# Two attention score loops: low-order product padded to 128 rows, maxima cut as columns and taken a batch ahead, q and k split in the projection stages

**Profile.** How to read it: one execution, slowest core, us unless ns; L and a number is a source line. 1 busy time by engine, 2 the same in 40 slices (tenths; PEclk the granted TensorE clock), 3 DMA queues, 4 the chain that set the end, 5 groups by cost and what they waited for, 6 DMA issues and landing times. The chain is left out here.

```text
span 3754.9 us, 36742 instructions
## 1 busy us (share of the span) xinstructions
PE 2069.3 (55%) x8953; PEld 1306.1 (35%) x8953; DVE 2065.8 (55%) x5611; ACT 836.5 (22%) x2002; POOL 649.7 (17%) x773
## 2 busy tenths in 40 slices
PE   3446999839543477883327632232232484378770
PEld 3423444416322254531314322222222242156660
DVE  7942333233377243334223499999999715545662
ACT  1132222215111222231104211111111252123320
POOL 0001111020314100001340100000000000771607
PEclk9985555569655688786758766666666696789985
DMA  5415332221001755203231250000000011144432
GB/s 213 185 43 89 55 60 39 59 71 40 18 20 30 119 86 81 50 21 102 82 48 51 74 218 0 0 0 0 0 0 1 0 34 49 47 138 120 138 98 61
DMA packets 282670, 238.54 MB, mean 64 GB/s; under 512 B 67499, under 2 KB 259144, under 8 KB 280190
## 3 DMA queue, kind: packets, MB, share of 16 engines
q1 hardware_dynamic: 266110, 207.74, 21.8%
q0 software_dynamic: 13824, 26.43, 2.7%
q10 hardware_dynamic: 2560, 2.37, 0.5%
HBM read 146.78 MB, written 83.23 MB: 61 GB/s over the span
## 5 line engine op out<-in xcount | busy, mean ns | idle before, releaser
L1132 DVE TENSOR_REDUCE a_peak<-a_pS 96x2 f32<-96x384 f32 x256 | 132.1, 551 | 321.4 <-PE a_pS L962 168.2
L1005 PE MATMUL a_pO<-a_prob,a_vrow 96*32 96x192 f32 x1024 | 294.8, 443 | 1.8
L1081 ACT ACTIVATE a_prob<-a_pT 96x384 f32<-96x384 f32 x256 | 123.8, 484 | 459.1 <-PE a_pT L994 459.1
L1977 PE MATMUL f3b_up<-f_w_up,f3b_xt 128*128 x540 | 183.9, 424 | 37.8 <-DVE f3b_xt L2030 28.0
L994 PE MATMUL a_pT<-a_qt,a_kt 19*96 19x192 bf16 (+1 forms) x512 | 163.9, 338 | 0.0
L1005 PEld LDWEIGHTS a_pO<-a_prob,a_vrow 96*32 96x32 f32 x1024 | 114.8, 138 | 106.4 <-issue 24.2
L3531 POOL TENSOR_TENSOR hT<-f_y,hT 128x128 f32 (+1 forms) x24 | 10.9, 454 | 814.4 <-ACT f_y L3656 814.4
L2036 DVE TENSOR_TENSOR f3b_hidden<-f3b_up,f3b_first 128x128 f32<-128x128 f32 x270 | 78.7, 291 | 122.6 <-ACT f3b_first L2015 120.9
L3683 DVE MATCH_REPLACE8 f_sel_proc<-f_top,f_sel_proc 128x256 f32<-128x256 f32 x360 | 144.4, 408 | 0.0
L2015 ACT ACTIVATE f3b_first<-f3b_up 128x128 f32<-128x128 f32 x270 | 75.0, 278 | 305.9 <-PE f3b_up L1977 302.8
L1160 DVE COPY a_o<-a_pO 64x192 f32<-64x192 f32 x128 | 44.5, 348 | 176.6 <-PE a_pO L1005 175.3
(11 more groups left out here) (580 smaller groups left out, 5554.1 us busy)
## 6 DMA issues: line engine op xcount, KB each, us to landing
tok_xin<-in_x_dram SPq DMA_DIRECT2D x16, 2048.0 KB
f_xs<-zeros SPq DMA_DIRECT2D x43, 512.0 KB, 4.7
f3b_x<-f_xs SPq DMA_DIRECT2D x270, 64.0 KB
f_ys<-f3b_y SPq DMA_DIRECT2D x270, 64.0 KB
parts<-a_split SPq DMA_DIRECT2D x32, 288.0 KB
a_final<-scratch SPq DMA_DIRECT2D x80, 96.0 KB, 2.0
a_qA<-parts SPq DMA_DIRECT2D x64, 96.0 KB, 3.9
scratch<-a_o SPq DMA_DIRECT2D x128, 48.0 KB, 1.9
```

Source lines behind the costliest of these rows:

```text
L1005: last = pe.matmul(to, vrow[:, n % 2, half, h, :], prob[:, h % 2, half, :], start=(half == 0), stop=(half == 1))
L1081: act.activation(prob[:, h % 2, :, :], pT[:, h % 2, 0:2 * T].rearrange("p (a t) -> p a t", a=2), ACT.Exp, scale=scale).then_inc(exp_done, 1)
L1132: dve.tensor_reduce(peak[:, n % 2, :, h], pS[:, h % 2, 0:2 * T].rearrange("p (a t) -> p a t", a=2), AX, ALU.max).then_inc(max_done, 1)
L1977: pe.matmul(up[:, b % 2, 0:2 * F], xt[:, b % 2, :], w_up[:, :, :, :].rearrange("p e k f -> p (e k f)")[:, bass.ds(e * (2 * F), 2 * F)], st ...
```

**Timings so far.**

| what | us |
|---|---|
| median of 3 runs (range) | 3765.08 (3757.62 to 3765.31) |
| the profiled execution's own time | 3756.76 |
| its span in the trace | 3754.9 |
| PE busy in the span | 2069.3 (55%) |
| DVE busy | 2065.8 (55%) |
| ACT busy | 836.5 (22%) |
| POOL busy | 649.7 (17%) |

**Task.**

```python
def _L0_attn_ref(x, W_qkv, b_qkv):
    q, k, v = jnp.split(x @ W_qkv + b_qkv, 3, axis=-1)
    scale = 1.0 / math.sqrt(math.sqrt(ch))                 # ch = 16
    qh = (q * scale).reshape(B * H, L, ch)                 # kh alike
    w = jax.nn.softmax(jnp.einsum('btc,bsc->bts', qh, kh), axis=-1)
    return jnp.einsum('bts,bsc->btc', w, v.reshape(B * H, L, ch)).reshape(B, L, -1)
...
def _lsh_attention(qk, v, rot):                            # second attention, per head, in chunks of 32 sorted by a hash
...
    bk = look_one_back(bq / jnp.maximum(nrm, 1e-12))       # this chunk and the one before
    dots = jnp.einsum('bcie,bcje->bcij', bq, bk) * D ** (-0.5)
    dots = jnp.where(self_mask, SELF_ATTN_VALUE, dots)     # -50000 for the token itself
    bo = jnp.einsum('bcij,bcje->bcie', jax.nn.softmax(dots, axis=-1), bvv)
```

**Modification.** The splits of q and k into bf16 parts leave `attend`: the first attention's are made in a new projection stage, `project_split`, and the second's in `project_split` (q) and in `unit_keys` (k), which is unrolled and gets the same cast, subtract, cast, subtract and store. In the first attention the low-order tiles `qt` and `kt` get 128 rows: `qt` is zero beyond its 19 rows and `kt` is 1.0; their data rows are copied by GpSimd from the stacked tiles and not loaded once more; groups of stacked tiles go from two batches to four. The first batch is loaded alone, the other three of its group after it. The maxima are negated and split into three bf16 parts on VectorE while they are columns, turned by one bf16 matmul with the identity to 24 rows, evacuated by one copy and stored by one DMA (two in the second attention) in place of three (six). Half of the score products and maxima of a batch are taken a batch earlier. The second attention's masks are built on VectorE for the one buffer and on GpSimd for the other.

```diff
...
-def attend(nc, R, tag, q, k, dst, scale, groups=None, self_value=None, own=None):
+def attend(nc, R, tag, dst, scale, groups=None, self_value=None, own=None):
 
     SLOT = T // HEADS
     local = groups is None
-    GROUP = 2 if local else 4
+    GROUP = 4
     W = GROUP * T
     GROUPS = B // GROUP
-    HW = 2 * T
-    SPLITS = N // HW
     RING = 3
-    MAX_AT, LOW_AT, ROWS = (HD, 0, HD + 3) if local else (HALF + 7, HALF + 10, HALF + 10 + HD)
+    MAX_AT, LOW_AT, ROWS = (HD, 0, P) if local else (HALF + 7, HALF + 10, HALF + 10 + HD)
     SIDES = 2
...
         peak = sb("peak", [HALF, 2, 2, HEADS])
-        neg = sb("neg", [HEADS, 2, T])
-        neg_rest = sb("neg_rest", [HEADS, T])
-        neg_parts = sb("neg_parts", [HEADS, 2, 3, T], BF16)
+        peak_parts, peak_rest = sb("peak_parts", [HALF, 2, 2, 3, HEADS], BF16), sb("peak_rest", [HALF, 2, HEADS])
+        neg_parts = sb("neg_parts", [3 * HEADS, 2, T], BF16)
         prob = sb("prob", [HALF, 2, 2, T])
...
+        def load_a(eng, which, first, count):
+
+            g, at = first // GROUP, T * (first % GROUP)
             for n, term in enumerate(TERMS):
-                src = parts[which, term[j], :, W * g:W * g + W].rearrange(heads, d=HD)
-                eng.dma_start(tile[g % 2][HD * n:HD * n + HD, :, :], src).then_inc(a_loaded[g % 2], 16)
+                src = parts[which, term[which], :, T * first:T * (first + count)].rearrange(heads, d=HD)
+                eng.dma_start((qA, kA)[which][g % 2][HD * n:HD * n + HD, :, at:at + T * count], src).then_inc(
+                    a_first if first + count < GROUP else a_loaded[g % 2], 16)
+
+        def a_ready(eng, n):
+
+            if n == 0:
+                eng.wait_ge(a_first, 256)
+            else:
+                eng.wait_ge(a_loaded[n // GROUP % 2], 256 * (n // GROUP // 2 + 1))
...
+        def build(eng, u):
+
+            ident, minus = R.bf["ident"][0:HALF, 0:HALF], R.bf["neg_diag"][0:HALF, 0:HALF]
+
+            def same(t):
+                eng.tensor_copy(t[0:HALF, :, :].rearrange("p h (a t) -> p (h a) t", a=2),
+                                ident.unsqueeze(1).to_broadcast([HALF, 2 * HEADS, HALF]))
+
+            def own_half(t):
+                for half in range(2):
+                    mine, other = (slice(HALF * a, HALF * a + HALF) for a in (half, 1 - half))
+                    eng.tensor_copy(t[0:HALF, half, :, mine], minus.unsqueeze(1).to_broadcast([HALF, HEADS, HALF]))
+                    last = eng.memset(t[0:HALF, half, :, other], 0.0)
+                return last
+
+            eng.memset(qs[u][HALF:ROWS, :, :], 0.0)
+            eng.memset(ks[u][HALF:ROWS, :, :, :], 0.0)
+            same(qs[u])
+            own_half(ks[u]).then_inc(s_built[u], 1)
+            eng.memset(kt[u][HALF:ROWS, :, :], 1.0)
+            same(kt[u])
+            own_half(qt[u]).then_inc(t_built[u], 1)
...
-                sp.wait_ge(neg_split, n + 1)
-                for part in range(3):
-                    src = neg_parts[:, u, part, :]
-                    if local:
-                        to = qt[u][MAX_AT + part:MAX_AT + part + 1, :, :]
-                        sp.dma_start(to, src).then_inc(max_stored[u], 16)
-                    else:
-                        for half in range(2):
-                            to = qt[u][MAX_AT + part:MAX_AT + part + 1, half, :, :]
-                            sp.dma_start(to, src).then_inc(max_stored[u], 16)
+                sp.wait_ge(neg_ready, n + 1)
+                src = neg_parts[:, u, :]
+                if local:
+                    sp.dma_start(qt[u][MAX_AT:MAX_AT + 3, :, :], src).then_inc(max_stored[u], 16)
+                else:
+                    for half in range(2):
+                        sp.dma_start(qt[u][MAX_AT:MAX_AT + 3, half, :, :], src).then_inc(max_stored[u], 16)
...
-            store_split(0)
-            store_split(1)
-            group_stored(sp, 0)
-            load_a(sp, 0, 0)
+            load_a(sp, 0, 0, 1)
             load_s(0)
             load_v(0)
             load_t(0)
+            load_a(sp, 0, 1, GROUP - 1)
             load_s(1)
             load_v(1)
-            for g in range(2, SPLITS):
-                store_split(g)
-            if local:
-                group_stored(sp, 1)
-                load_a(sp, 1, 0)
-                load_a(sp, 1, 1)
             store_max(0)
+            load_s(2)
             for n in range(B):
+                if n + 2 < B:
+                    load_v(n + 2)
+                if n >= 2:
+                    load_final(n - 2)
                 if n + 1 < B:
                     load_t(n + 1)
-                if n + 2 < B:
+                if n >= 1 and n + 2 < B:
                     load_s(n + 2)
-                    load_v(n + 2)
+                if n + 1 < B:
+                    store_max(n + 1)
                 if n >= 1:
                     store_out(n - 1)
-                if n >= 2:
-                    load_final(n - 2)
-                ahead = n // GROUP + (2 if local else 1)
+                ahead = n // GROUP + 1
                 if n % GROUP < 2 and ahead < GROUPS:
                     if local:
-                        sp.wait_ge(copied, 2 * GROUP * (ahead - 1))
+                        need(sp, copied, 2 * GROUP * (ahead - 1))
+                        for u in range(2):
+                            need(sp, t_built[u], GROUP // 2 * (ahead - 1))
                     else:
                         need(sp, shifted_ready, HEADS * GROUP * (ahead - 1))
-                    group_stored(sp, ahead)
-                    load_a(sp, ahead, n % GROUP)
-                if n + 1 < B:
-                    store_max(n + 1)
+                    load_a(sp, n % GROUP, GROUP * ahead, GROUP)
...
+            def place_low(n):
+
+                u, at = n % 2, T * (n % GROUP)
+                a_ready(pool, n)
+                need(pool, shifted_ready, HEADS * (n - 1))
+                for t, whole, term in ((qt, qA, 6), (kt, kA, 2)):
+                    rows = whole[n // GROUP % 2][HD * term:HD * term + HD, :, at:at + T]
+                    last = pool.tensor_copy(by_position(t[u][0:HD, :, :]), by_slot(rows))
+                last.then_inc(t_built[u], 1)
+
             if local:
-                for u in range(2):
-                    last = pool.memset(kt[u][:, :, :], 1.0)
-                last.then_inc(ones_placed, 1)
-                pool.wait_ge(ones_placed, 1)
+                pool.wait_ge(rows_set, 4)
+                for n in range(B):
+                    place_low(n)
             else:
-                ident, minus = R.bf["ident"][0:HALF, 0:HALF], R.bf["neg_diag"][0:HALF, 0:HALF]
-                tall, wide = [HALF, 2 * HEADS, HALF], [HALF, HEADS, HALF]
-
-                def same(t):
-                    pool.tensor_copy(t[0:HALF, :, :].rearrange("p h (a t) -> p (h a) t", a=2),
-                                     ident.unsqueeze(1).to_broadcast(tall))
-
-                def own_half(t):
-                    for half in range(2):
-                        mine, other = (slice(HALF * a, HALF * a + HALF) for a in (half, 1 - half))
-                        pool.tensor_copy(t[0:HALF, half, :, mine], minus.unsqueeze(1).to_broadcast(wide))
-                        last = pool.memset(t[0:HALF, half, :, other], 0.0)
-                    return last
-
-                for u in range(2):
-                    pool.memset(qs[u][HALF:ROWS, :, :], 0.0)
-                    pool.memset(ks[u][HALF:ROWS, :, :, :], 0.0)
-                    same(qs[u])
-                    own_half(ks[u]).then_inc(s_built[u], 1)
-                    pool.memset(kt[u][HALF:ROWS, :, :], 1.0)
-                    same(kt[u])
-                    own_half(qt[u]).then_inc(t_built[u], 1)
-
-            def place_low(n):
-
-                u = n % 2
-                pool.wait_ge(t_loaded[u], 32 * (n // 2 + 1))
-                need(pool, shifted_ready, HEADS * (n - 1))
-                for which, t in enumerate((qt, kt)):
-                    last = pool.tensor_copy(by_position(t[u][0:HD, :, :]), by_slot(low_in[u][:, which, :, :]))
-                last.then_inc(t_built[u], 1)
-
-            chain = Chain(pool, pool_order)
-            for n in range(B):
-                u = n % 2
-                if local:
-                    place_low(n)
-                pool.wait_ge(neg_ready, 2 * n + 2)
-                if n > 0:
-                    pool.wait_ge(neg_split, n)
-                need(pool, max_stored[u], (48 if local else 96) * (n // 2))
-                chain(pool.tensor_tensor(neg_rest[:, :], neg[:, u, :], neg_parts[:, u, 0, :], ALU.subtract))
-                chain(pool.tensor_copy(neg_parts[:, u, 1, :], neg_rest[:, :]))
-                pool.tensor_tensor(neg_parts[:, u, 2, :], neg_rest[:, :], neg_parts[:, u, 1, :], ALU.subtract).then_inc(
-                    neg_split, 1)
+                build(pool, 1)
...
-                if local:
-                    pe.wait_ge(max_done, HEADS * n + HEADS)
-                else:
```

(180 more changed lines are left out.)

119 lines of the change are left out of this document (59 added, 60 removed).

**Forecast.** It took TensorE, at half clock (0.50), to bound the first attention's loop, with PE idle before the loops and waiting in the second. 187 + 30 + 45 + 45 = 307 us off 3765 gave 3460 us, range 3385 to 3580.

**Effect.** New time over old: 0.9319, so faster.

The changed kernel takes 3505.49 us (median of 4 executions, 3501.53 to 3520.77) against 3765.19 us before (also 4 executions, 3757.62 to 3771.0): a ratio of 0.9319 with a 95% interval of 0.9285 to 0.9352, 260 us less.

A forecast was written before the change was run, and what follows sets the result against it.

The forecast's parts named there:

- First loop: First attention's batch loop: clock rises from 0.50 to about 0.9 or more, about 412 us becomes about 226, 187 us less.
- The reason given, that the padded products fill the array as densely as the second attention's: First attention's loop: 19 rows made 128 feed the array at least as densely as the second attention's, lifting the clock.
- The first set-up: Before the first attention's loop, where PE stands idle: splitting moves into the projections, 30 us less.
- net of longer projections: Both stretches before the loops: the 30 us and 45 us savings were claimed with longer projections already taken off.
- The second set-up: Before the second attention's loop, PE mostly idle during splits and mask building: splitting moves into the projections, 45 us less.
- The second loop: Second attention's loop: of 67.7 us in 15 PE waits ahead of L992, one per batch, about 45 us recovered.
- a batch ahead: Second attention's loop: maxima taken a batch earlier, one of the reasons given for recovering about 45 us of waits.
- The way to the other side: Zero rows do not lift the clock, first loop stays at 412 us, other savings eaten, near 3780 us; slower 0.03.
- The sum: Whole kernel: 187 + 30 + 45 + 45 = 307 us less, from 3765 to about 3460 us.

**Why the prediction was right, and where its reasons were not.**

**The main cause.** In the first attention's loop TensorE computes each block of scores a second time, with the maximum taken off, by a pair of products (the shifted products): one over 128 rows, and a low-order one over only 19. Padding the two tiles of the low-order one to 128 rows, alone, brought the kernel before from 3762 to 3578 us, 184 of the 260 us of the full change; taking only the padding out of the changed kernel brought it from 3505 to 3685 us. In the traces the loop goes from 405 us at a granted clock of 0.50 (1.2 GHz) to 239 us at a mean of 0.88.

**First loop, forecast 187 us, measured 167 us** (172 us by the run that takes the padding out). The forecast scaled the loop by the clock alone, from 0.50 to the 0.91 of one 20 us slice of the second attention's loop, whose mean was 0.82. The clock came out at 0.88, and the size was nearly right, but in part by luck: two effects make it up, and one was left out. At the same 0.50 a batch takes 26.26 us with 19 rows and 22.02 us with 72, because shifted products start every 0.16 us instead of 0.32 us: an estimated 68 us over the loop. The other 104 us go with the clock; a batch takes 12.90 us when it is at 1.00 (2.4 GHz). What the forecast left out on the other side ate up much of the first effect: the loop does not reach 16 x 12.90 = 206 us since it starts at 0.50, fell back on the way (0.58 from 360 to 380 us) and waits while the stacked tiles of the next four batches are loaded (the group loads; TensorE busy 14.46 of 20 us at a DMA share of 1.07).

**The reason given, that the padded products fill the array as densely as the second attention's, failed.** Filling the tiles to 64 rows left the kernel at 3690 us, as slow as 19, with 0.32 us between products and a clock of 0.50; 72 rows gave 0.16 us, and 96 rows the whole gain (3520 us). The step lies between 64 and 72 rows, and up to 64 density buys nothing. With 19 and 64 rows a weight load of 0.15 us begins 0.17 us after the last one has ended, so loads and products take turns; with 72 and 128 rows the loads follow each other without a gap and lie under the running product. The Trainium skill, "TensorEngine Tiling (Array Packing)", under "Available Configurations" and "Key Properties", has row tilings of 32, 64 and 128 rows, and says that changing the tiling mode drains TensorE; the place of the step and the exposed loads agree with this, though no row of the trace names the mode. It can also be read off the second attention before the change: at the start of its loop its 122-row products and their 128-row partners started every 0.16 us at 0.50. Why the clock stays at 0.50 while loads and products take turns is only shown as going together. Above the step density may still matter to the clock: with 72 rows, in the one execution taken, it fell in two group loads as it does with 128, but came back only after some 37 us (24 us at most with 128) and the second time not at all, with 130 us of the loop left. This stays open.

**The first set-up, forecast 30 us less, measured 3 us less.** The step that failed is "net of longer projections". The splits did leave the set-up, which is 23 us shorter from the projection's end to the loop, but the projection with its splits is 19 us longer. It is paced by the stores of its parts: ScalarE's first cast of each 512-column piece (L701) waits for the store of the piece two before it. And the second cast of the piece between (L705) comes behind that wait in ScalarE's order, so that piece's own store (L668) is issued only when the other has landed: there are two store buffers, but one store at a time. In the changed kernel:

```profile
263.67 0.62 ACT L701 CAST a_qkv_split<-a_q 128x512 bf16<-128x512 f32 x1 [2.37 <-DMA parts<-a_qkv_split]
...
264.71 1.13 ACT L705 CAST a_qkv_split<-a_qkv_rest 128x512 bf16<-128x512 f32 x2
...
266.24 0.96 SPq L668 DMA_DIRECT2D parts<-a_qkv_split  x2
...
269.96 0.62 ACT L701 CAST a_qkv_split<-a_q 128x512 bf16<-128x512 f32 x1 [2.38 <-DMA parts<-a_qkv_split]
```

A piece takes 6.3 us, in which the DMA engines are busy for 0.47 of the time, where the old projection needed 17.41 us of matmuls for all six. The idle time moved; it did not go. No run tried another order of the casts.

**The second set-up, forecast 45 us less, measured 36 us less in the set-up and 25 us more in the projection and the keys**, 10 us in all: the same step failed again. The casts of the new splits wait for their stores in the same way and order: 9.7 us in 4 waits in the projection, 16.1 us in 4 in the keys.

**The second loop, forecast 45 us less, measured 64 us less.** TensorE's wait ahead of the shifted products, 67.7 us in 15 parts, one per batch, went; 27.1 us in 6 waits ahead of score products came. In all TensorE's idle time in the loop fell by 34 us, and its busy time by 30 us, at a mean clock of 0.92 instead of 0.82; the forecast counted the waits alone. Of the reasons given, "a batch ahead" was hardly needed: with the old order and all else as changed the loop took 258 us against 253. What is left by elimination is the shorter way of the maxima to their rows (4.6 us less from their transposition to the end of issuing their stores, two instead of six) and storing them ahead of the group loads.

**The way to the other side**, that zero rows do not lift the clock, did not come about at 128 rows; it is what 64 rows did (the clock at 0.50 throughout, 3690 us).

**The sum** of 307 us was 236 us in the traces and 260 us by the medians; two of its four terms, the set-ups, held 61 of the missing 71 us, the first loop another 20, and the second loop gave 19 back; the rest, some 9 us, lies behind the second loop, in stages that the change does not touch.

**What to carry to other kernels.**

A matmul of few rows that alternates with 128-row matmuls can cost twice its streaming time, and its neighbours as well: here all of them started every 0.32 us instead of 0.16 us. Read the distance between starts in the timeline, and not TensorE's busy share, which stood at 100% while loads and products took turns; zero rows beyond 64 then cost TensorE nothing here and take the alternation away. And work moved out of an idle stretch into a pipelined stage is only gained if that stage does not become the pace itself: here two store buffers did not help, since one engine's program order let each store start only when the one before it had landed.

**What the runs showed of the hardware that was not expected.**

Weight loads of 128x96 and 19x96 elements took 0.15 us each, and 64x96 the same, but whether they hide under the running product changed between 64 and 72 rows: 0.32 and 0.16 us from start to start for the same 192 columns at 0.50. TensorE was shown busy for 410.34 of 410.34 us while its granted clock stayed at 0.50 throughout, so busy time and clock have to be read apart. In the changed kernel's first loop the clock fell from 1.00 only where the loads of the next four batches made TensorE wait; with 96 and 128 rows it was back within some 24 us, with 72 rows after some 37 us or, in the loop's last 130 us, not at all (one execution of each in the traces).
